# Weight transposes in bursts, or spread between the projection matmuls

## What was changed

The two calls `pump(5)` in each block from gb 2 on (one after K or Q, one after V) are taken out. Instead one unit is emitted ahead of each of the 8 chunks of K (or Q) and two ahead of each of the 4 groups of V, 16 units a block.

```diff
+    pump_on = [False]
...
 def emit_K(gb):
             for e in range(DC):
                 ph = e % 2
+                if pump_on[0]:
+                    pump(1)
                 E.qwait("t", "a", a_xns)
...
 def emit_V(gb):
             for sti in range(4):
+                if pump_on[0]:
+                    pump(2)
                 vtgt = psD[:, 0:1024] if sti % 2 == 0                     else psA[:, 1024:2048]
...
 def emit_Q(sb):
             for e in range(DC):
                 ph = e % 2
+                if pump_on[0]:
+                    pump(1)
                 E.qwait("t", "a", xnsm[16 + sb])
...
         for gb in range(NB):
+            if gb == 2:
+                pump_on[0] = True
             if kv:
                 emit_K(gb)
             elif nphase >= 4:
                 emit_Q(gb - 16)
-            if gb >= 2:
-                pump(5)
...
             if kv:
                 emit_V(gb)
-            if gb >= 2:
-                pump(5)
```

## The computation

```python
xn = _layernorm(x)
q, k, v = xn @ Wq, xn @ Wk, xn @ Wv          # 1024 x 1024 each
w = softmax(causal(q @ k.T) / sqrt(1024))
s = w @ v
h = silu(xn @ (w_gate/127).T) * (xn @ (w_up/127).T)   # hidden 3072
g = silu(h @ (w_down/127).T)
x = x + s * g
```

## Where the time went without the edit

| what | us |
|---|---|
| two timed runs | 2023.45 and 2293.38 (median 2158.42) |
| profiled execution, its own time | 2021.03 |
| its span, slowest of 8 cores | 2019.5 |
| TensorE busy with matmuls | 1667.2 (83%) |
| ScalarE busy | 539.3 (27%) |
| DMA | mean 159 GB/s |

### One profiled run, no edit

How to read it: one execution, slowest core, us unless ns; L and a number is a source line. 1 busy time by engine, 2 the same in 40 slices (tenths; PEclk the granted TensorE clock), 3 DMA queues, 4 the chain that set the end, 5 groups by cost and what they waited for, 6 DMA issues and landing times.

```text
span 2019.5 us, 23687 instructions; the slowest of 8 cores (2003.3 to 2019.5 us)
## 1 busy us (share of the span) xinstructions
PE 1667.2 (83%) x8544; PEld 795.7 (39%) x8544; DVE 364.3 (18%) x900; ACT 539.3 (27%) x826; POOL 82.1 (4%) x149
## 2 busy tenths in 40 slices
PE   0778888887888998799989999876669778889796
PEld 0334444443444444244434444332334334344343
DVE  4322233222222434011100111001111010100101
ACT  0324544433444443111111111001122222223222
POOL 0000000000000000000000000000000010100000
PEclk9989889887888998899999999997889899989898
DMA  9953768863322432533300332008677777876773
GB/s 192 201 154 115 183 178 219 203 159 132 130 110 110 154 105 63 157 74 74 72 1 19 76 74 63 0 28 285 229 271 253 259 265 264 275 263 243 273 285 139
DMA packets 165744, 320.60 MB, mean 159 GB/s; under 512 B 105088, under 2 KB 111232, under 8 KB 143104
## 3 DMA queue, kind: packets, MB, share of 16 engines
q0 software_dynamic: 29968, 151.00, 25.4%
q1 hardware_dynamic: 124144, 149.20, 24.2%
q10 hardware_dynamic: 11520, 18.88, 2.6%
HBM read 283.41 MB, written 60.82 MB: 170 GB/s over the span
## 4 chain that ended last, share of the span: by engine, by line
PE 75%; DMA 9%; ACT 6%; another core or an unknown queue 3%; issue 3%; DVE 2%; ACTq 1%; POOL 1%; SPq 0%; DVEq 0%; POOLq 0%
PE psBC L449 12%; PE psA L784 9%; PE psD L640 8%; PE psA L598 8%; PE psBC L735 6%; PE psD L735 6%; PE psD L479 5%; DMA vbuf<-vv_s 5%; PE psA L479 5%; PE psBC L608 4%; PE psD L608 4%; PE psBC L505 3%; ACT wts L285 2%; DMA kT_s<-kst 2%
## 5 line engine op out<-in xcount | busy, mean ns | idle before, releaser
L449 PE MATMUL psBC<-xns,wk_b 128*128 128x512 bf16 x1024 | 243.0, 401 | 22.0 <-ACT kst L459 20.7
L735 PE MATMUL psBC<-vbuf,pT 128*128 128x512 bf16 x512 | 133.1, 407 | 88.4 <-DMA vbuf<-vv_s 88.4
L598 PE MATMUL psA<-xnq,wgu 128*128 128x512 bf16 x768 | 178.0, 386 | 14.5 <-DMA wgu<-wuT_s 10.0
L640 PE MATMUL psD<-wdT_b,hact 128*128 128x512 bf16 x768 | 168.3, 379 | 21.3 <-ACT g_b L649 17.7
L449 PEld LDWEIGHTS psBC<-xns,wk_b 128*128 128x128 bf16 x1024 | 104.7, 103 | 155.0 <-issue 48.4
L784 PE MATMUL psA<-kbuf,qT 128*128 128x512 bf16 x608 | 141.9, 387 | 9.2 <-DMA kbuf<-kT_s 9.2
L735 PE MATMUL psD<-vbuf,pT 128*128 128x512 bf16 x576 | 140.0, 387 | 10.7 <-DMA vbuf<-vv_s 6.7
L403 DVE TENSOR_SCALAR xnr<-xkb,mvall,rstdall 128x1024 bf16<-128x1024 f32 x80 | 62.7, 811 | 466.4 <-PE psA L416 464.3
L713 ACT ACTIVATE pT<-psA 128x1024 bf16<-128x1024 bf16 x72 | 70.3, 976 | 276.0 <-PE psA L696 276.0
L416 PE MATMUL psA<-ident_b,xnr 128*128 128x128 bf16 x640 | 64.6, 267 | 84.2 <-DMA wq_b<-wq 59.3
L797 DVE TENSOR_TENSOR psA<-psA,maskb 128x512 f32<-128x512 f32 x16 | 11.2, 700 | 654.7 <-PE psA L784 654.7
(11 more groups left out here) (60 smaller groups left out, 1406.7 us busy)
## 6 DMA issues: line engine op xcount, KB each, us to landing
vbuf<-vv_s POOLq DMA_DIRECT2D x72, 1024.0 KB, 6.2
kbuf<-kT_s SPq DMA_DIRECT2D x40, 1024.0 KB, 7.2
xkb<-xk SPq DMA_DIRECT2D x16, 2048.0 KB, 14.3
kbufX<-kT_s SPq DMA_DIRECT2D x32, 1024.0 KB, 6.4
kT_s<-kst POOLq DMA_DIRECT2D x16, 1024.0 KB, 5.0
vv_s<-vst POOLq DMA_DIRECT2D x16, 1024.0 KB, 5.1
wgu<-wgT_s SPq DMA_DIRECT2D x48, 256.0 KB, 3.0
wgu<-wuT_s SPq DMA_DIRECT2D x48, 256.0 KB, 3.5
```

Of the source, the lines that this page charges most:

```text
L449: (lambda t, dcc=dcc, pb=pb, e=e, ph=ph: t.matmul(psBC[:, ph * 512:(ph + 1) * 512], wk_b[:, dcc, e * 128:(e + 1) * 128], xns[:, pb, dcc, : ...
L598: gb=gb: t.matmul(psA[:, gb + sh * 512:gb + (sh + 1) * 512], wgu[:, par, 0, dcc, :], xnq[:, dcc, qs + sh * 512:qs + (sh + 1) * 512], start ...
L640: fns.append(lambda t, hb=hb, sti=sti, eh=eh: t.matmul(psD[:, eh * 512:(eh + 1) * 512], hact[:, hb, sti * 128:(sti + 1) * 128], wdT_b[:, h ...
L735: ph=ph, tgt=tgt, nv=nv: t.matmul(tgt[:, eh * 512:(eh + 1) * 512], pT[:, ph, sl, kt, :], vbuf[:, ph, kt, eh * 512:(eh + 1) * 512], start=( ...
```

## Expected

TensorE was taken to set the first stage's pace, about 160 to 660 us, with all else fitting beside its matmuls. Sum: 2021 - 58 - 30 + 10 = 1943 us, range 1905 to 1985 us.

## Timing with the edit

Change in run time: -4.1%.

| | before | after |
|---|---|---|
| median | 2029.98 us (10 runs) | 1945.85 us (11 runs) |
| profiled execution's span, slowest core | 2019.5 us | 1941.5 us |
| TensorE busy, whole program | 1667.2 us | 1627.4 us |
| ratio | | 0.959, 95% interval 0.9572 to 0.9607 |

The account below looks back on a forecast made before the run.

Parts of the forecast that it names:

- the one named: First stage: TensorE stands still 64.1 us while ScalarE empties PSUM halves between burst transposes, and matmuls run slower afterwards.
- Nearly all of the 64.1 us to go, say 58: First-stage weight transposes: of TensorE's 64.1 us standing still for ScalarE's PSUM copies, 58 us would go.
- it fits into a K chunk: ScalarE, about half idle in the first stage, fits its one copy per transpose unit into a K chunk.
- 30 us of speed returned: Slow matmuls after the bursts cost some 33 us over eleven blocks; 30 us counted as returned.
- 3 us a block together: Behind the bursts, K group 15.44 us instead of 13.98 and first V group 5.21 instead of 3.62.
- a little more: Transposes beside the slow K and V matmuls were said to cost a little extra, with no separate figure.
- 10 us for late landings: Half a weight matrix used per block leaves each load one block to land; 10 us added for lateness.
- the forecast estimated 39: Block length at 16 units: 28 us plus 7 of weight transposes plus 4 of projection transposes, 39 us.
- The strongest way to no gain: Denser traffic slows loads; four later halves each 20 us late return 80 us, time about 2,020 us.

## Review

### Why the prediction was right, and which of its terms were off

The forecast was 1943 us, made of 58 us of waits taken away, 30 us of matmul speed returned and 10 us for late weight loads; the median is 1945.85 us. That the sum came within 3 us is partly luck: each of its terms was too large or too small by 5 to 11 us, and the errors cancelled.

- **The main cause is the one named: TensorE no longer stands still while ScalarE empties PSUM, and no longer slows down after that.** In bursts of five, the weight transposes waited 64.1 us for ScalarE's copies; spread between the K and V matmuls they wait 17.1 us, and TensorE's granted clock in the stage is 0.96 instead of 0.90. Doing the units earlier is not the cause: 16 units a block in two bursts of eight took 2033.39 us, 0.7% more than before, and 10 units a block, spread, took 1920.04 us, a ratio of 0.9507. Spreading only the half beside K gave 1972.68 us, a ratio of 0.9775, about half of the gain.
- **"Nearly all of the 64.1 us to go, say 58" was too much.** 47.0 us went. Of the 17.1 us left, 12.0 lie in four places where ScalarE's next copy into the staging buffer was itself held up by a store that still read it; the forecast took ScalarE's copy to be always in time because it fits into a K chunk, and left out what the copy waits for. ScalarE's timeline after shows one such place:

```profile
324.74 0.33 ACTq L299 DMA_DIRECT2D wdT_s<-wts  x1
332.75 0.60 ACT L287 ACTIVATE wts<-psA 128x512 bf16<-128x512 bf16 x1 [8.10 <-DMA wdT_s<-wts]
```

- **"30 us of speed returned" was too little, and it was put in the wrong place.** TensorE's busy time in the stage fell by 38.7 us. The forecast priced the slow K group and the slow first V group behind each burst at 3 us a block together, and the transposes beside them at only "a little more". It took both prices from the slowest groups, 15.44 us for K and 5.21 for V; elsewhere whole K groups took 13.97 to 15.34 us and first V groups 3.62 to 4.54. With each matmul counted up to the start of the next, K and V had 20.6 us to give back over the whole stage (407.7 us against 387.1 for 1792 matmuls at the full-speed 0.216 us) and gave back 10.9. The transposes gave back 27.9 us, 14.8 of them in the ladder (the transposes of the next block's rows), which had stood right behind a burst. So the mechanism was right, and that the term came near its size is luck.
- **"10 us for late landings" was too little by 5, and its reason holds in part.** TensorE waited 14.7 us for two weight halves (the int32 weights come in six half-matrices). A block of K, V, ladder and 16 units runs from 182.50 to about 219.96 us, 37.5 us where the forecast estimated 39; a half had to land within it. The two halves of the second weight matrix took a median of 49.1 us instead of 38.2 and came late; the two of the third took 31.2 instead of 31.6 and did not. That the denser traffic slowed the first pair fits a DMA share of 0.94 in that block, but no run shows it by itself. With 10 units a block, spread, this wait is gone.
- **The strongest way to no gain**, four weight halves each landing 20 us late, did not come: two were late, by 11.8 and 3.0 us on the slowest core.

The sum by what was measured: 47.0 us of waits on ScalarE and 38.7 us of speed gained, 14.7 us of weight loads and 3.3 us of ladder waits lost, and 8.5 us gained on one wait of K. That makes 76.2 us, the shortening of the stage. The wait of K, 8.6 us in the kernel before, came from the weights too: ScalarE, which should have emptied K's PSUM, stood at a copy of transposed weights until an earlier store had left the staging buffer. So what the forecast left out, the store behind ScalarE's copy, was to be seen in the kernel before:

```profile
456.91 0.60 ACT L285 ACTIVATE wts<-psA 128x512 bf16<-128x512 bf16 x1 [9.18 <-DMA wdT_s<-wts]
```

The Trainium skill, in "TensorE: Matmul & The Clock Gate", section "A second HAM failure mode: psum-queue depth-cycling", tells of a kernel whose TensorE paused briefly between groups of matmuls as it went round its PSUM banks, and whose clock therefore swung between its two levels. The trace agrees: with pauses of at most 2.0 us at the weight transposes the granted clock was 0.90, and 0.96 with most of them gone, while the mean of the V matmuls that lie far from the pauses is 379 ns in both.

### What to carry to other kernels

Where a second engine must empty PSUM after each small TensorE group, put such groups singly between long matmul groups instead of one after the other; the wait is then covered and the clock stays up, which here was worth as much again as the wait. Look for a `busy` that falls together with the idle time: when pauses go, price the slow matmuls behind them as well, those of any short group standing behind the pause above all. Spreading and rate are two knobs: check that what the faster rate asks of the loads still lands within one block, here 37.5 us against a load of 49.1.

### What the runs showed of the hardware beyond this

A big load went with slow small stores that another engine issued. In the change a 128 KB store of transposed weights took a median of 2.2 us to land over the stage, but 13.7 us between 316 and 346 us, when a weight half was in flight for nearly all of the time, and 2.1 us between 357 and 396 us, when none was:

```profile
wst<-wd POOLq DMA_DIRECT2D x1, 3072.0 KB, 26.5
vv_s<-vst POOLq DMA_DIRECT2D x1, 1024.0 KB, 7.7
wdT_s<-wts ACTq DMA_DIRECT2D x7, 128.0 KB, 13.7
```

In that stretch the DMA engines were busy nearly all the time, and the pauses that followed let the granted clock fall to 0.68 between 330 and 352 us. The Trainium skill, in "DMA: Bandwidth & Descriptors", section "Issuing engines are not separate DMA queues", says that transfers started from ScalarE, SyncE or GpSimd run in the end on the same 16 DMA engines and interleave there. The trace agrees: the stores from ScalarE's queue took six times as long while the load from GpSimd's was in flight.
